# Slot rows, slot stores, late weight loads and the first attention's lag in a four-layer transformer kernel

**Profiler page.** One profiled execution on the slowest core, in us unless ns is written; L12 is line 12 of the kernel. 1 busy time (PEld: TensorE's weight loads), 2 busy tenths in 40 slices (PEclk: granted clock), 3 DMA queues, 4 the chain that ended last, 5 costly groups with the idle time before them and its releaser, 6 DMA issues.

```text
span 1117.5 us, 29137 instructions
## 1 busy us (share of the span) xinstructions
PE 921.3 (82%) x9559; PEld 572.2 (51%) x9559; DVE 748.2 (67%) x2005; ACT 684.5 (61%) x1493; POOL 466.4 (42%) x994
## 2 busy tenths in 40 slices
PE   3888889895767665699999985968799889999898
PEld 2744444442445433344554543857764445554698
DVE  2566767665997889967888885236526766767444
ACT  3555656554875566667777652634566657775475
POOL 5411357662124514311234346467551268881300
PEclk9999989896667858799999997999899989999999
DMA  6988677537699991000000001766640001100011
GB/s 173 158 89 116 50 96 84 70 33 198 108 164 166 162 164 16 1 1 2 2 11 12 11 14 43 195 176 182 201 123 18 2 21 40 40 21 3 6 36 35
DMA packets 301915, 84.95 MB, mean 76 GB/s; under 512 B 211929, under 2 KB 288633, under 8 KB 301786
## 3 DMA queue, kind: packets, MB, share of 16 engines
q1 hardware_dynamic: 295834, 68.42, 37.9%
q0 software_dynamic: 5088, 14.57, 4.1%
q10 hardware_dynamic: 864, 0.27, 0.1%
HBM read 50.70 MB, written 35.51 MB: 77 GB/s over the span
## 4 chain that ended last, share of the span: by engine, by line
PE 56%; DVE 21%; issue 9%; DMA 5%; POOL 3%; ACT 3%; SPq 3%; DVEq 0%; ACTq 0%; POOLq 0%
PE bank L1238 15%; DVE nmax L1692 7%; PE bank L1270 6%; PE bank L1360 3%; PE bank L1252 3%; PE bank L1598 3%; PE bank L1590 2%; PE bank L1241 2%; DVE small L1874 2%; PE bank L1544 2%; PE bank L1228 2%; PE bank L1369 2%; DMA q_one<-expert_rows 2%; PE bank L1556 2%; DMA token_rows<-q_one,slot_row_int 2%
## 5 line engine op out<-in xcount | busy, mean ns | idle before, releaser
L1692 DVE TENSOR_REDUCE nmax<-bank 128x8 f32<-128x1024 f32 x192 | 234.7, 1223 | 128.3 <-PE bank L1241 127.3
L926 ACT ACTIVATE probs_space<-bank 128x1024 f32<-128x1024 f32 x192 | 196.7, 1024 | 157.4 <-PE bank L1252 156.5
L1238 PE MATMUL bank<-q_one,k_all 32*128 32x512 f32 x768 | 220.8, 645 | 29.6 <-DVE nmax L1692 24.3
L1241 PE MATMUL bank<-k_one,q_all 32*128 32x512 f32 x768 | 220.1, 648 | 2.4 <-DVE nmax L1692 1.1
L1270 PEld LDWEIGHTS bank<-probs_space,vals 128*32 128x32 f32 x3072 | 73.5, 110 | 124.2 <-issue 123.6
L1270 PE MATMUL bank<-probs_space,vals 128*32 128x128 f32 x3072 | 126.2, 283 | 0.0
L1238 PEld LDWEIGHTS bank<-q_one,k_all 32*128 32x128 f32 x768 | 62.9, 188 | 59.0 <-issue 55.4
L708 POOL CAST nmax_parts<-nmax 128x16 bf16<-128x16 f32 x64 | 12.7, 198 | 182.5 <-DVE nmax L1692 162.7
L936 ACT ACTIVATE k_one<-k_all,one_head 128x512 f32<-128x512 f32 x96 | 68.9, 722 | 21.8 <-DVE k_all L1716 20.3
L1252 PE MATMUL bank<-nmax_one,ones_bf 12*128 12x512 bf16 x384 | 78.7, 383 | 0.0
L633 POOL TENSOR_TENSOR var_b<-stats 128x8 f32<-128x8 f32 (+3 forms) x33 | 7.5, 226 | 164.8 <-DVE stats L1627 163.4
(11 more groups left out here) (285 smaller groups left out, 2230.8 us busy)
## 6 DMA issues: line engine op xcount, KB each, us to landing
expert_rows<-zeros SPq DMA_DIRECT2D x8, 2322.0 KB, 38.5
context<-expert_w SPq DMA_DIRECT2D x46, 322.0 KB
late<-_L_ffn_down_weights_dram POOLq DMA_DIRECT2D x9, 512.0 KB, 5.4
late<-in_L_ffn_up_weights_dram POOLq DMA_DIRECT2D x9, 512.0 KB, 4.2
q_one<-expert_rows SPq DMA_DIRECT2D x46, 64.5 KB
q_scratch<-late SPq DMA_DIRECT2D x8, 256.0 KB
v_scratch<-moe_w SPq DMA_DIRECT2D x8, 256.0 KB, 3.1
vals<-v_scratch SPq DMA_DIRECT2D x8, 256.0 KB, 7.0
```

What stands on the lines that cost most here:

```text
L926: act.activation(probs[:, 2 * g:2 * g + 2, :, :].rearrange("k g i q -> k (g i q)"), bank_pair[1][:, :, :].rearrange("k g f -> k (g f)"), A ...
L1238: pe.matmul(bank[2 + s], group(k_all, u, 2 * g + s), group(q_one, u, 2 * g + s), start=not masked, stop=False)
L1241: m = pe.matmul(bank[s], group(q_all, v, 2 * f + s), group(k_one, v, 2 * f + s), start=not masked, stop=True)
L1692: dve.tensor_reduce(nmax[:, u % 2, 0, :].rearrange("q (g i) -> q g i", i=HG)[:, 2 * g:2 * g + 2, :], bank_pair[0][:, :, :].rearrange("q g ...
```

**Starting point.**

| what | value |
|---|---|
| time, 3 runs | median 1119.49 us, 1119.37 to 1123.93 |
| profiled execution | 1119.24 us, span 1117.5 us |
| mean granted PE clock | 0.918 |
| PE busy | 921.3 us (82%) |
| DVE, ACT, POOL busy | 748.2, 684.5, 466.4 us |
| the chain that ended last | PE 56%, DVE 21%, issue 9%, DMA 5%, POOL 3%, sync queue 3% |

**Computes.**

```python
x = x + tanh(g_xattn[0]) * L0_xattn(layernorm(x), ctx)        # 16 heads of 8, per batch row of 128 tokens
x = x + tanh(g_ffn[0])   * L0_ffn(layernorm(x), w1, w2)       # quantised weights and activations, gelu
x = x + tanh(g_xattn[1]) * L1_xattn(layernorm(x), ctx, mask)  # one head
x = x + tanh(g_ffn[1])   * L1_ffn(layernorm(x), w_gate, w_up, w_down)
x = x + tanh(g_xattn[2]) * L2_xattn(layernorm(x), ctx, w_q, w_kv, w_concat)
x = x + tanh(g_ffn[2])   * L2_ffn(layernorm(x))
x = x + tanh(g_xattn[3]) * L3_xattn(layernorm(x), ctx, mask)
x = x + tanh(g_ffn[3])   * L3_ffn(layernorm(x))               # butterfly products of 9 stages, gelu

def L2_ffn(x):                                                # 4096 tokens, one expert of 8 for each
    route_prob = softmax(t @ switch_w + switch_b)
    routes = argmax(route_prob)
    out[t of expert e] = gelu(t @ w1[e] + b1[e]) @ w2[e] + b2[e]   # 128 -> 512 -> 128
    return out * max(route_prob)
```

**Modification.** Rows of a slot: the sync queue waits for `G_row` (VectorE has read the token column of slot s - 8) where it waited for the store of slot s - 8. Row and weight loads of the slots are counted by four semaphores each where there were two. `slot_y` moves to another buffer and has six places. The first part's slot table is built one step at a time in the last four iterations of L2 that precede F2. In L0 the lag goes from four tiles to five, and the steps of F0 beside the last iterations shift by one. Weights of later layers are loaded after L0's transfers, but for one load; the five quantised weights are issued by GpSimd. GpSimd's butterfly steps in F2 and L3 begin two slots or tiles later.

The diff, cut to its core, with the indentation reduced by eight:

```diff
+OUT_RING = 6
+WAYS = 4
...
-slot_y = slot_space[:, 3 * HID:4 * HID].rearrange("p (n d) -> p n d", d=P)
+slot_y = early[:, 0:OUT_RING * P].rearrange("p (n d) -> p n d", d=P)
...
-ATT = {"L0": dict(number=0, gate=0, lag=4), "L2": dict(number=1, gate=2, lag=2),
+ATT = {"L0": dict(number=0, gate=0, lag=5), "L2": dict(number=1, gate=2, lag=2),
...
-    return (part * NS_PART - i + 3) // 4
+    return (part * NS_PART - i + OUT_RING - 1) // OUT_RING
...
+
+def rows_in(slot):
+    way, n = slot % WAYS, slot // WAYS
+    return (f"q_out_slot_in{way}" if way < 2 else f"st_v_slot_in{way - 2}"), 16 * (NQ // 2 + n)
+
+def weights_in(slot):
+    way, n = slot % WAYS, slot // WAYS
+    return ((f"L0_oo_slot_w{way}", 16 * (NT // 2 + n)) if way < 2 else
+            (f"L0_v_slot_w{way - 2}", 16 * (NQ // 2 + n)))
+
+def rows_out(slot):
+    return f"G_back{slot % OUT_RING}", 16 * (slot // OUT_RING)
...
         sp.dma_start(l3_wo[:, :], A["L3_xattn_WO"]).then_inc(S("w_att"), 16)
-        sp.dma_start(switch_w[:, :], A["L2_ffn_switch_w"]).then_inc(S("w_moe"), 16)
-        sp.dma_start(switch_b[:, :], row("L2_ffn_switch_b")).then_inc(S("w_moe"), 16)
-        sp.dma_start(con_bias[:, 0, :], row("L3_ffn_b_con")).then_inc(S("w_con"), 16)
-        sp.dma_start(con_bias[:, 1, :], row("L3_ffn_down_bias")).then_inc(S("w_con"), 16)
-        sp.dma_start(up_row[:, :], A["L3_ffn_up_bias"].unsqueeze(0)).then_inc(S("w_con"), 16)
-        sp.dma_start(con_nat[:, :, :], A["L3_ffn_W_con"].rearrange("(c p) d -> p c d", p=P)
-                     ).then_inc(S("w_con"), 16)
+        sp.dma_start(switch_w[:, :], A["L2_ffn_switch_w"]).then_inc(S("w_att"), 16)
+        sp.dma_start(switch_b[:, :], row("L2_ffn_switch_b")).then_inc(S("w_att"), 16)
+        sp.dma_start(con_bias[:, 0, :], row("L3_ffn_b_con")).then_inc(S("w_f3"), 16)
+        sp.dma_start(con_bias[:, 1, :], row("L3_ffn_down_bias")).then_inc(S("w_f3"), 16)
+        sp.dma_start(up_row[:, :], A["L3_ffn_up_bias"].unsqueeze(0)).then_inc(S("w_f3"), 16)
         sp.dma_start(mask_nat[:, :], A["mask_BxS2_ik0"]).then_inc(S("keep_in"), 16)
...
                 past(sp, "t_pv", 2 * (QT * c - QT))
-                sp.wait_ge(S(f"st_v{c % 2}"), 16 * (c // 2 + 1))
+                sp.wait_ge(S(f"st_v_slot_in{c % 2}"), 16 * (c // 2 + 1))
                 sp.dma_start(vals[:, c % 2 * QT:c % 2 * QT + QT, :, 0:DH].rearrange("k j h d -> k (j h) d"),
                              v_scratch[QT * c:QT * c + QT].rearrange("u h i d -> i (u h) d")
-                             ).then_inc(S(f"L0_v{c % 2}"), 16)
+                             ).then_inc(S(f"L0_v_slot_w{c % 2}"), 16)
             c = t + PROJECT
...
                 for n, (scratch, stage, name) in enumerate(((q_scratch, stage_q, "q_out_slot_in"),
-                                                            (v_scratch, stage_v, "st_v"))):
+                                                            (v_scratch, stage_v, "st_v_slot_in"))):
                     sp.wait_ge(S("a_qv"), 2 * c + n + 1)
...
             if t == 1:
-                later_weights()
-            if 3 <= t < 8:
-                quantised_layers_weight(t - 3)
+                sp.dma_start(con_nat[:, :, :], A["L3_ffn_W_con"].rearrange("(c p) d -> p c d", p=P)
+                             ).then_inc(S("w_con"), 16)
...
+    later_weights()
...
-            for i in range(4):
-                sp.wait_ge(S(f"G_back{i}"), 16 * slots_before(part + 1, i))
+            for i in range(OUT_RING):
+                name, stored = rows_out(i)
+                sp.wait_ge(S(name), stored + 16 * slots_before(part + 1, i))
...
                 returned_rows(0)
-            if s_no >= RING:
-                sp.wait_ge(S(f"G_back{s_no % 4}"), 16 * ((s_no - RING) // 4 + 1))
-            sp.wait_ge(S(f"q_out_slot_in{s_no % 2}"), 16 * (NQ // 2 + s_no // 2))
+            past(sp, "G_row", s_no - RING + 1)
+            name, landed = rows_in(s_no)
+            past(sp, name, landed)
             part = s_no // NS_PART
...
             sp.dma_start(slot_x[:, s_no % RING, :], expert_rows[bass.ds(row, P), :]
-                         ).then_inc(S(f"q_out_slot_in{s_no % 2}"), 16)
+                         ).then_inc(S(name), 16)
             past(sp, "G_yo", s_no - WEIGHT_RING + 1)
-            past(sp, f"w1_in{s_no % 2}", 16 * (s_no // 2))
+            name, landed = weights_in(s_no)
+            past(sp, name, landed)
             sp.dma_start(weight_ring[:, s_no % WEIGHT_RING, :],
                          expert_w[bass.ds(row // REGION - part * (NE + 1), 1)].rearrange("e d f -> (e d) f")
-                         ).then_inc(S(f"w1_in{s_no % 2}"), 16)
+                         ).then_inc(S(name), 16)
         returned_rows(1)
...
-            elif v > 8:
+            elif v > 10:
...
+    def quantised_layers_weight(i):
+        name = ("L0_ffn_w1", "L0_ffn_w2", "L1_ffn_w_gate", "L1_ffn_w_up", "L1_ffn_w_down")[i]
+        if i in (1, 4):
+            pool.dma_start(quant_src[i], A[name]).then_inc(S("w_quant"), 16)
+        else:
+            pool.dma_start(quant_src[i].rearrange("p (c d) -> p c d", d=P),
+                         A[name].rearrange("(c p) d -> p c d", p=P)).then_inc(S("w_quant"), 16)
+
     for v in range(NT):
         split_maxima(0, v)
+        if 1 <= v < 6:
+            quantised_layers_weight(v - 1)
         if v == DOWN_FROM - 4:
...
+            name, _ = rows_out(s_no)
...
-                in_=slot_y[:, s_no % 4, :], in_offset=None).then_inc(S(f"G_back{s_no % 4}"), 16)
+                in_=slot_y[:, s_no % OUT_RING, :], in_offset=None).then_inc(S(name), 16)
...
-            elif s_no == 12:
+            elif s_no == 14:
...
-            elif 14 <= s_no < RETURN_FROM and s_no % 2 == 0:
+            elif 16 <= s_no < RETURN_FROM and s_no % 2 == 0:
...
-        if "F0" in phases and t > NT - 1:
-            bit_ffn("F0", False, range(t - NT - 5, t - NT - 4) if t < NT + 3 else range(-2, NP))
+        if "F0" in phases and t > NT:
+            bit_ffn("F0", False, range(t - NT - 6, t - NT - 5) if t < NT + 4 else range(-2, NP))
...
-        if "F0" in phases and t == NT:
+        if "F0" in phases and t == NT + 1:
...
-        if "F0" in phases and t > NT - 1:
-            bit_ffn("F0", False, range(t - NT - 4, t - NT - 3) if t < NT + 3 else range(-1, NP))
+        if "F0" in phases and t > NT:
+            bit_ffn("F0", False, range(t - NT - 5, t - NT - 4) if t < NT + 4 else range(-1, NP))
...
             if live(t + 2, NS):
-                pe.wait_ge(S(f"q_out_slot_in{t % 2}"), 16 * (NQ // 2 + (t + 2) // 2 + 1))
+                name, landed = rows_in(t + 2)
+                pe.wait_ge(S(name), landed + 16)
                 past(pe, "G_xe", t + 1)
...
                 past(pe, "G_ge", t)
-                pe.wait_ge(S(f"w1_in{(t + 1) % 2}"), 16 * ((t + 1) // 2 + 1))
+                name, landed = weights_in(t + 1)
+                pe.wait_ge(S(name), landed + 16)
                 for c in range(NC):
...
-                    dve.wait_ge(S(f"L0_oo{(t - 1) % 2}"), 16 * ((t - 1) // 2))
+                    dve.wait_ge(S(f"L0_oo_slot_w{(t - 1) % 2}"), 16 * ((t - 1) // 2))
...
     for t in iterations("L0"):
-        if t > NT:
-            first_steps(t - 1)
+        if t > NT + 1:
+            first_steps(t - 2)
         iteration(t)
...
+    def slot_table(part, step):
...
     if "L2" in phases:
         iteration = attention("L2")
         for t in range(iterations("L2").start, NT + 2):
             iteration(t)
+            if t >= NT - 2:
+                slot_table(0, t - (NT - 2))
     if "F2" in phases:
-        def slot_table(part, step):
...
-        for step in range(4):
-            slot_table(0, step)
         gates_of(0)
...
-                dve.tensor_tensor(slot_row_int[:, of_slot], slot_row[:, of_slot], token, ALU.add)
+                dve.tensor_tensor(slot_row_int[:, of_slot], slot_row[:, of_slot], token, ALU.add
+                                  ).then_inc(S("G_row"), 1)
...
-                past(dve, f"G_back{(t - 1) % 4}", 16 * ((t - 1) // 4))
-                dve.tensor_tensor(slot_y[:, (t - 1) % 4, :], bank[(4, 6)[(t - 1) % 2]][:, 0:P],
+                if t - 1 >= OUT_RING:
+                    name, stored = rows_out(t - 1)
+                    dve.wait_ge(S(name), stored)
+                dve.tensor_tensor(slot_y[:, (t - 1) % OUT_RING, :], bank[(4, 6)[(t - 1) % 2]][:, 0:P],
```

More of the change, by code:

```diff
@@ L420, in row @@
                 return A[name].unsqueeze(0).broadcast_to([P, A[name].shape[0]])
[L422 to L428, removed]
             def later_weights():
-                for n in range(2):
-                    sp.wait_ge(S(f"q_out_slot_in{n}"), 16 * NQ // 2)
                 sp.dma_start(l2_wq[:, :], A["L2_xattn_w_q"]).then_inc(S("w_att"), 16)
@@ L458, in l0_rows @@
                                      o_tok[:, u % 2, :].rearrange("i (h d) -> i h d", d=DH)
-                                     ).then_inc(S(f"L0_oo{u % 2}"), 16)
```

(67 more changed lines are left out.)

1 line of the change is left out of this document (removed).

**After the run.** The kernel now needs 2.9% less time.

| | before | after |
|---|---|---|
| median of 4 runs each | 1119.43 us (1112.35 to 1123.93) | 1086.73 us (1080.26 to 1089.87) |
| ratio, 95% interval | 1 | 0.9706 (0.9638 to 0.9774) |
| profiled execution, span | 1119.24, 1117.5 us | 1088.01, 1086.3 us |

The kernel became 32.7 us faster, 1.6 times the 21 us forecast. Measured again later, the same kernel had 0.9685 (0.9644 to 0.9726).

The account below looks back on a forecast made before the run. The prediction saw two stretches to gain from, chiefly the expert stage, where TensorE waits for slot rows, and the first attention. Loop 13, start 6 and first attention 2 made 21 us: 1119.5 becomes 1098 us, range 1084 to 1111.

Parts of the forecast that it names:

- The loop: Expert stage of 46 slots: of TensorE's 23.9 us of waits for rows, 13 us come back once row loads skip the store wait.
- The start of the slots: Before the first slot: table built during the attention's last tiles, so rows are there when it ends; 7 us less 1.
- The 1 us that was taken off for VectorE beside the maxima: Last tiles of the attention before the slots: the slot table's work on VectorE costs 1 us of the 7 gained.
- The first attention: Sync queue freed of a 5.40 us weight load and a fifth tile of lag: TensorE saves some 4 us, 2 net.
- The added drain iteration: After the first attention, from the fifth tile of lag: no row prices it, put at 2 us of cost.
- The way to slower: GpSimd falls behind, stores fill all six buffers, loop keeps 134 us, drain and late transfers add 8: 1128 us; slower 0.06.

**Why the prediction was right in direction and range, and too small in size.**

The forecast was 1098 us, in a range of 1084 to 1111 us; measured were 1086.7 us against 1119.4 us. The main cause of the 32.7 us is the slot loop, which goes through 46 slots of 128 rows of one expert: its row loads no longer wait for the store of the slot eight before. In profiles the loop took 132.5 us before and 117.5 us after, 15 us less, and the changed kernel with only that wait put back took 1100.8 us, 13 us more, with a loop of 132.7 us. The next largest parts are the first attention and its drain, 6.6 us in the first pair of profiles, and the last attention, 6.7 us.

**The loop: mechanism right, size nearly right.** The prediction read 23.9 us of waits for slot rows on TensorE, a store of 4.87 us followed by a row load in the chain of waits, and DMA engines 0.63 busy, and expected 13 us back. It was 15.0 us. The reasoning that the load would run several slots early held: the sync queue waited 29.0 us for stores in the loop before and 0.3 us for its new condition after. That six output buffers matter only together with this also came out: they brought nothing while the wait stood, and the wait's removal alone in the kernel before brought 9.3 us of the 15 (and 2 to 9 us of the time). That the DMA engines had room was right on average; they moved 201 GB/s in the loop instead of 177. It was not right where it counts now: around one of the longest waits for rows that are left, from 762 to 772 us, they were 0.96 busy at 307 GB/s.

**The start of the slots: the term was mis-sized, 6 us forecast, about 3 measured.** The change works out where the slots begin (the slot table, four steps on VectorE) during the last tiles of the attention ahead, and the prediction said that the first rows are then there when the attention ends. They were not. The fourth step stands in program order behind the last of those iterations' work on VectorE; it ended at 682.48 us, 8.5 us after the last scores (673.97 us), where it had ended 12 us after them in the kernel before, and the first row load took 3.41 us from 685.58 us. The start took 28.9 us before and 25.6 us after; with the table put back behind the attention it was 28.5 us. The 1 us that was taken off for VectorE beside the maxima doesn't show: at a granted clock of 1.00 the attention ahead took 185.4 to 185.5 us with the table late and 185.5 and 185.8 us with it early. Begun three iterations earlier still, the table did bring the first slots 5 us forward, but the attention then took 189 us where 187 us was usual at its clock of 0.99, and the loop 117.4 us where 113.9 us had been reached, so in the time nothing could be seen of it. Work that is moved far ahead on an engine that is 0.8 busy with the maxima is not free.

**The first attention: the term was mis-sized, 2 us forecast, 6.6 us in the first pair of profiles and some 11 us over all of them.** Here each tile goes to DRAM and back and is projected some iterations later, after a lag of four tiles before and five now. The prediction counted TensorE's waits for these tiles in one trace (4.2 us) and took 2 off for the longer drain. What failed is that price. It is too small twice. First, the waits vary: the four profiles with a lag of four and the weights in the sync queue had 4.2, 12.1, 7.7 and 5.2 us of them, with single ones up to 5.7 us, and all nine with a lag of five had none. Second, a wait costs more than itself: the same matmuls kept TensorE busy for 165.3 to 167.9 us at a granted clock of 0.94 or 0.95 in those four, and for 157.7 to 163.8 us at 0.96 to 1.00 in the nine. The attention and its drain together took 433 us in the mean of the four and 422 us in the mean of the nine. The added drain iteration, put at 2 us, cost about 1: that stretch was 240.9 us in the mean with a lag of five and 240.1 us in the four. With both the lag and the queue undone the changed kernel took 1099.6 us, and with either alone 1087.6 and 1090.2 us, against 1088.1 us. The prediction treated the two as parts of one sum; they are two remedies for one wait.

**The last attention: missing from the sum, 6.7 us in the pair.** The prediction named the butterfly steps only as a danger. That the change begins them two tiles later was in the diff, and what they collide with was in the trace: two additions of 0.34 us each on VectorE that took 3.51 us together while GpSimd multiplied for 3.59 us, then TensorE at a granted clock of 0.50 for 9.5 us. Begun at tile 9 again in the changed kernel, they cost 4.9 us in that stretch, with additions of 3.51 us; moved to tile 11 in the kernel before, the stretch was 6.2 us shorter. In the time of the whole kernel that last run showed nothing (a ratio of 0.9992, 0.9955 to 1.0029); its profile had a first attention 9.7 us longer, which hides more than what was looked for. So this part of the gain is shown in its stretch and not in the total.

**The way to slower** (GpSimd falls behind with its five added issues, and stores fill all six buffers) didn't happen. GpSimd's busy time was 465.9 us, as before (466.4), and the loop shrank. It is close in one place: GpSimd's scatters of rows and stores follow each other from 704 to 729 us, and the next store, landed at 733.5 us, is what VectorE, the weight load and the next row load waited for.

Part of what is left in the loop was shown too. In the changed kernel the sync queue waits for all stores of the first half of the slots before it reads their results back, and issues no rows meanwhile; with the same reads two slots later the loop took 113.9 us in place of 117.5, and that kernel took 1083.1 us, 5 us under the changed kernel measured beside it.

The sum of the pair: 7.9 - 1.3 for the first attention and its drain, 3.3 - 1.0 for the start less L2, 15.0 for the loop, 6.7 for the last attention and 0.5 ahead of all make 31.1 of the 31.2 us between the two spans. Part of each is the granted clock, which differs from one profile of the same kernel to the next, so these sizes are good to a few us. The forecast missed chiefly in what it left out and in what it read once. That the time fell inside the range, 2.7 us above its lower end, is partly luck: the misses had both signs, and with the 6 us counted for the start in place of 3 it would have been at or below that end.

**What to carry to other kernels.**

A wait on a queue that issues in order delays everything behind it, so ask of each wait what it truly protects: a row load needed its buffer to be read, not the result of that slot to be stored, and that wait cost 15 us of the loop. Price a wait for memory by its spread over several executions and not by one trace, add what the clock loses behind it, and count two remedies for the same wait once. Before a difference between two profiles of one stretch is put down to an edit, compare the granted clock in both. Read every small edit of a diff against the timeline of the engines at that moment: one that moved GpSimd's work by two tiles moved 5 to 7 us of its stretch.

**What the runs showed of the hardware.**

Two VectorE additions of 128x128 with both inputs in SBUF took 3.51 us together while GpSimd's products of 128x512 (1.8 us each), which read SBUF too, ran, and 0.60 us without them; the largest single one was 1.85 us. The maximum that followed, which reads PSUM, took its usual 1.21 us while GpSimd was still at work. The Trainium skill, "SBUF — State Buffer", section "SBUF: two separate sides", says that VectorE and GpSimd share a port pair under an exclusive lock that one of them holds for a whole instruction, and that a VectorE operation with two SBUF inputs takes part in it against a GpSimd operation that reads SBUF. The traces here agree: the additions were slow in the three kernels that begin those products at tile 9 (the longest single one 1.84 or 1.85 us) and took 0.35 us at most where they begin at tile 11.

A gap of 3.5 us in one engine's small work cost more than itself: TensorE had 1.74 us of work in 5.5 us, and the next 9.5 us ran at a granted clock of 0.50, the level of 1.2 GHz. With the products begun at tile 9 in the changed kernel the gap was the same; TensorE had 1.68 us of work in 5.5 us, and the clock was 0.81 in these and 0.75 in the next 9.5 us. The Trainium skill, "TensorE: Matmul & The Clock Gate", Part 1, says that the gate follows how busy the array has been; the rows agree.

The clock also differs between executions of one kernel that do the same work: the second attention of the changed kernel ran at a mean granted clock of 0.98 in one profile and 0.95 in the other, TensorE was busy for 177.7 and 183.3 us with 1918 matmuls each, and the stretch took 188.0 and 192.9 us.

The way to DRAM and back in the first attention is not steady: the same stretch of kernels with a lag of four tiles took 188.7 to 199.2 us in five profiles, with single waits of up to 5.7 us; in the kernel before, the reads back landed after 3.0 us at the median and after 8.0 us at the most. This is not the only source of spread in the whole time: the kernel before spread over 9.0 us where four kernels with a lag of five measured beside it spread over 2.1 to 2.7 us each, but in other sets of runs kernels with a lag of five spread over 7 to 10 us too.
